# Another order for rank matmuls, key transposes, scores and masks in a chunked attention stage

### What does this kernel compute?

```python
q = _phi((x @ W_Q.T).reshape(b, t, H, DK))      # H = 8 heads, DK = 64
k = _phi((x @ W_K.T).reshape(b, t, H, DK))      # _phi(u) = elu(u) + 1
v = (x @ W_V.T).reshape(b, t, H, DK)
def step(carry, inp):                           # over t
    S = g4 * S + einsum('bhi,bhj->bhij', kt, vt)
    z = g3 * z + kt
    num = einsum('bhij,bhi->bhj', S, qt)
    den = sum(z * qt, axis=-1, keepdims=True) + EPS
    return ((S, z), num / den)
...
gate = sigmoid(x @ W_g_w.T + W_g_b)
return (outputs * gate) @ W_O.T
...
x = _layernorm(x + attention(x))
# router of the expert layer
probs = softmax(x @ gate_w.T)
w, idx = top_k(probs, 2)
```

### What does the change do?

Three orders change. On TensorE the ranks of the chunk before leave the middle of the y transposes in `output` and stand ahead of the key transposes, the scores of b=0 go between the key transposes of b=0 and b=1, and the scores of b=2 go behind the first half of the values of b=1. On VectorE the mask of b=0 goes ahead of the key decay of b=1.

```diff
@@ output(c), TensorE
                         mm.then_inc(tr_full[k], 1)
-                        if b == 1 and c > 1:
-
-                            ranks(c - 1)
@@ one(c, s, first, last), TensorE
                         project(c, s, range(0 if first else 2, 2 * NM), first)
                         project_vg(c, s, 0)
+                    if c > 1:
+                        ranks(c - 1)
                     if not last:
                         turn_k(c, 0, first)
+                        scores(c, 0, first)
                         turn_k(c, 1, first)
-                        scores(c, 0, first)
                     if not first:
                         output(c)
@@
                     if not last:
-                        scores(c, 2, first)
                         turn_k(c, 2, first)
                         values(c, 1, 0, first)
+                        scores(c, 2, first)
                         project_vg(c, s, 2)
                         values(c, 1, 1, first)
@@ one(c, s, first, last), VectorE
                         add_gate_bias(c, 0, first)
                         decay_k(c, 0, first)
+                        mask(c, 0, first)
                         decay_k(c, 1, first)
-                        mask(c, 0, first)
                     if c > 1:
                         place(c - 1)
```

### Where does the old version spend its time?

The page is one execution under the profiler, slowest core; times in us unless marked ns, Lnnn a source line. Parts: engine busy times, 40 slices in busy tenths (PEclk is TensorE's granted clock), DMA queues, the critical chain, the costliest instruction groups (busy, mean ns, idle before and its releaser), DMA issues. The chain is left out here.

```text
span 1914.0 us, 31389 instructions
## 1 busy us (share of the span) xinstructions
PE 1748.8 (91%) x11050; PEld 1473.1 (77%) x11050; DVE 1365.7 (71%) x2912; ACT 813.7 (43%) x1361; POOL 1109.8 (58%) x877
## 2 busy tenths in 40 slices
PE   4999999999949999999999997698888886999997
PEld 3888888888949999999999997584555555666665
DVE  4676677767526666666666632859999999888884
ACT  4332333322236666666666511453444343343433
POOL 2444544553458898898898710102444443888886
PEclk9999999999969999999999999799999998999999
DMA  3001100113265656656656692410000000000000
GB/s 122 12 23 45 34 29 29 45 34 109 73 214 191 222 189 202 214 194 205 206 200 208 221 367 94 152 45 1 1 1 1 1 0 1 1 13 22 11 23 22
DMA packets 53567, 180.66 MB, mean 94 GB/s; under 512 B 7414, under 2 KB 27510, under 8 KB 38358
## 3 DMA queue, kind: packets, MB, share of 16 engines
q1 hardware_dynamic: 46982, 161.49, 25.5%
q0 software_dynamic: 6480, 17.83, 2.5%
HBM read 155.96 MB, written 24.42 MB: 94 GB/s over the span
## 5 line engine op out<-in xcount | busy, mean ns | idle before, releaser
L1737 POOL TENSOR_TENSOR up_lo<-up_raw,up_hi 128x1024 fp32r<-128x1024 f32 x120 | 284.0, 2395 | 9.7 <-ACT up_hi L1544 9.7
L1676 DVE SCALAR_TENSOR_TENSOR silu<-tanh,gate_ps 128x512 f32<-128x512 f32 x120 | 82.5, 687 | 132.7 <-ACT tanh L1590 132.7
L1454 PE MATMUL up_ps<-x_hi,up_hi 128*128 128x256 f32 x480 | 142.1, 296 | 9.2 <-DVE h_lo L1629 6.8
L1454 PE MATMUL gate_ps<-x_hi,up_hi 128*128 128x256 f32 x480 | 135.7, 283 | 7.0 <-issue 7.0
L2432 PE MATMUL out_ps<-v,keptT 128*128 128x256 f32 x512 | 124.6, 399 | 16.4 <-ACT keptT L2553 16.4
L1744 POOL TENSOR_TENSOR down_lo<-down_raw,down_hi 128x2048 fp32r<-128x2048 f32 x30 | 138.6, 4620 | 0.7
L1472 PE MATMUL y_ps<-down_hi,h_hi 128*128 128x256 f32 x480 | 138.5, 289 | 0.0
L1544 ACT CAST up_hi<-up_raw 128x1024 fp32r<-128x1024 f32 x120 | 127.0, 1060 | 25.1 <-DMA up_raw<-in_gupT 25.1
L1476 PE MATMUL y_ps<-down_hi,h_lo 128*128 128x256 f32 x480 | 135.6, 283 | 0.0
L1457 PE MATMUL up_ps<-x_hi,up_lo 128*128 128x256 f32 x480 | 135.6, 282 | 0.0
L1474 PE MATMUL y_ps<-down_lo,h_hi 128*128 128x256 f32 x480 | 135.4, 282 | 0.0
(11 more groups left out here) (398 smaller groups left out, 5308.0 us busy)
## 6 DMA issues: line engine op xcount, KB each, us to landing
up_raw<-in_gupT SPq DMA_DIRECT2D x66, 1024.0 KB, 5.5
down_raw<-in_downT SPq DMA_DIRECT2D x33, 1024.0 KB, 4.9
y_back<-by_token SPq DMA_DIRECT2D x8, 1024.0 KB, 5.4
xs<-dispatch SPq DMA_DIRECT2D x30, 260.0 KB, 2.8
up_one<-in_gupT SPq DMA_DIRECT2D x6, 1024.0 KB, 7.5
xT<-in_xT SPq DMA_DIRECT2D x8, 512.0 KB, 3.6
xin<-in_x SPq DMA_DIRECT2D x8, 512.0 KB, 3.6
up_two<-in_gupT SPq DMA_DIRECT2D x4, 1024.0 KB, 7.7
```

The lines of the kernel that those rows point to most:

```text
L1454: nc.tensor.matmul(out, up_hi[:, m, cols], x_hi[:, d, :], start=(d == 0), stop=False)
L1737: nc.gpsimd.tensor_tensor(up_lo[:, tiles, :], up_raw[:, n * G * PIECE:(n + 1) * G * PIECE].rearrange("p (m n) -> p m n", m=G), up_hi[:, ti ...
```

### How long did it take before?

| | |
|---|---|
| median of 3 runs | 1916.11 us (1915.85 to 1917.07) |
| the profiled execution | 1916.11 us, span 1914.0 us |
| busy over the span: PE | 1748.8 us (91%) |
| DVE | 1365.7 us (71%) |
| POOL | 1109.8 us (58%) |
| ACT | 813.7 us (43%) |
| PE busy in 200 to 280 us | 78.43 of 80 us, granted clock 1.00 |

### What was predicted before the run?

TensorE was taken to set the pace, with VectorE waiting for it. A 2.5 us later output product in each of rounds 2 to 7 gave 15 us: 1916.1 + 15 = 1931 us, range 1922 to 1936.

### What happened to the run time?

Slower: a run takes 1.2% more time than it did.

The changed kernel took 1939.08 us (1936.74 to 1940.72, 4 runs) against 1916.28 us: ratio 1.0116, interval 1.0100 to 1.0133, slower by 22.8 us (1.2%) where 15 was forecast, and outside the range that ended at 1936. In the profiled executions the spans are 1936.6 and 1914.0 us. The granted clock of TensorE over the whole span is 0.977 after and 0.976 before.

What follows compares the result with a forecast made beforehand.

Steps and rivals of the forecast that it cites:

- Two waits on banks: Each round, TensorE idles 1.0 us before the rank matmuls (pj1) and 1.2 us before the y transposes of b=1 (tr1).
- ScalarE's copy of yT: In the y transposes, TensorE loses another 0.4 us to the yT copy of b=1.
- the stretch to the output product: The output product starts near 268.4 instead of 265.88: 2.5 us, paid by rounds 2 to 7, 15 us.
- the chain from the key transposes of b=0: Keys 0 to 263.36, scores to 264.5, mask to 265.85, decay to 266.5, before the y transposes of b=1.
- The filler: Rank matmuls, 0.49 us in all, fill the second pair of y transposes' wait for ScalarE's copy.
- Scores of b=2: Moved behind values, they let VectorE skip up to 1.9 us of waiting; TensorE had no gap there, so nothing counted.
- The shift: After the output product, the delay is handed on whole, since each next step starts from TensorE.
- The smaller rounds: Round 1 pays about 1.2 us, round 0 may gain 1 us, the last round has neither bank wait.
- The strongest way to the other side: VectorE's chain, 1.9 us shorter in 7 rounds, reaches the project phase: 1916 - 13 = 1903 us; faster 0.05.

### Why the forecast named the main waits and fell short in size

**The main cause.** TensorE paces this stage with hardly a gap, and the new orders make it wait for PSUM banks that VectorE and ScalarE still read. A round grew from 58.2 to 61.6 us: 2.70 us up to the output product, 0.48 us around the scores of b=2 and 0.22 us at the values of b=3. The clock is not the cause: 0.977 of full speed was granted over the span after and 0.976 before. The three parts, each put into the kernel before alone, cost 11.0 us (ranks in front of the key transposes), 7.5 us (scores and mask of b=0 earlier) and 4.9 us (scores of b=2 later): 23.4 us together, against 22.8 us for the whole change. At the last output product, counted from the first key transpose, the parts are 9.4, 7.9 and 4.5 us late, 21.8 us together, and the whole change 21.9 us.

**Two waits on banks and their place: right.** The forecast said that the rank matmuls would wait for VectorE's bias addition in bank pj1, since they write where the gate projection lies. They wait 0.87 us in each of six rounds. Counted from the start of the gate projection, the key transposes came after 1.50 us before (259.95 to 261.45) and after 2.98 us now (267.35 to 270.33), 1.48 us later, of which 0.44 us are the ranks themselves. It also said that the y transposes of b=1 would wait 1.2 us for the key decay of b=1, which now stands behind 1.3 us of mask; they wait 1.04 us. And it gave 0.4 us for ScalarE's copy of yT; it is 0.33 us. Yet the stretch to the output product was forecast 2.5 us longer and is 2.70 us longer: over six rounds 1.2 us of the miss. What it had too short is the chain from the key transposes of b=0 over scores, mask and decay to the y transposes of b=1, 3.6 us in the forecast and 3.79 us in the trace (270.33 to 274.12): it let TensorE start at the end of the decay, and TensorE started 0.15 us behind it (273.97 and 274.12).

**The filler.** The forecast saw that the rank matmuls filled a wait for ScalarE's copy. With the ranks put behind the scores of b=0, where no bank holds them, the kernel is still 3.0 us slower: that is what the filler was worth, by itself. With the ranks ahead of the key transposes the trace is 9.4 us late at the last output product, so 6.4 us come with their place in front.

**Scores of b=2: the step that failed.** The forecast reasoned that TensorE ran there without a gap and counted nothing. With the scores of b=2 alone moved, the kernel took 4.9 us more, and its trace is 4.5 us late at the last output product. This is the largest term of the 7.8 us that the forecast was short; 1939.1 less 4.5 us, an estimate, is 1934.6 us and would lie inside the range.

A stretch without gaps can still hide a dependence: the scores, 1.09 us of work, had covered the time in which ScalarE copies the transposed rows out of tr0 and tr1. With them gone, the key transposes of b=2 follow the row transposes directly and want the bank that is just being read. Timeline of PE of the changed kernel:

```profile
290.56 1.04 PE L642 MATMUL tr<-ident,rows 128*128 128x128 f32 x8
291.83 0.66 PE L678 MATMUL tr<-ident,qk 128*128 128x128 f32 x4 [0.24 <-ACT x1T L829]
...
294.21 1.16 PE L692 MATMUL sc<-qk 64*128 64x128 f32 x16
295.30 0.50 PE L548 MATMUL pj<-wv_hi,xT_hi 128*128 128x512 f32 x1
```

From the row transposes to the projection it is 4.74 us, before 4.26: 0.48 us in each of seven rounds, 3.4 us. Of it 0.30 us come with the wait for x1T (1.27 us from row to key transposes, where scores had followed after 0.97), and about 0.18 us with the 64-row scores now entered behind the values (1.89 us from the values to the scores, against 1.71 from the values to the projection). With the key transposes of b=2 set between the values and the scores both were gone: the stretch took 4.29 us.

In the kernel before, TensorE's weight loads stood idle before the scores of b=2, which follow the row transposes there:

```profile
281.42 0.97 PEld L695 LDWEIGHTS sc<-qk 64*128 64x128 f32 x16 [0.17 <-issue]
```

The Trainium skill ("TensorEngine Tiling (Array Packing)", section "Key Properties") says that a change of tiling mode drains TensorE. The trace agrees that an entry into the 64-row scores leaves a gap, the 0.17 us of this row. How much of the 0.18 us behind the values is such a drain no run separates. Between the key transposes, entry and return together cost 0.06 us (2.12 us from the first key transpose to the first y transpose, against 2.06).

**The shift was not handed on evenly.** This step failed too: the forecast took every later step to follow TensorE. But VectorE and GpSimd shifted against each other, and one of VectorE's operations does not end before GpSimd has subtracted xT_hi from xT (2.4 us). The product of the router's exponentials with their reciprocal sums took 0.76 us before and 0.98 us after, and TensorE's start of the values of b=3 came about 0.2 us later in rounds 3 to 6 (2.38 instead of 2.16 us behind the first matmul of the next round's projection), 0.8 us in all. It comes with the scores of b=2: with these alone moved the product took 0.93 to 0.96 us in rounds 3 to 6 and the values came 2.33 to 2.36 us behind, while the ranks alone, or scores and mask of b=0 alone, left 0.75 to 0.78 and 2.15 to 2.18 us. In rounds 2 to 6 of all eight profiled kernels that distance is the product's duration and 1.40 us. When the key transposes of b=2 were put behind the values instead, the same product took 1.49 us and the kernel was 3.6 us slower though the wait for x1T was gone. Timelines of POOL and DVE of the changed kernel:

```profile
306.55 2.36 POOL L1256 TENSOR_TENSOR xT_lo<-xT,xT_hi 128x1024 fp32r<-128x1024 f32 x1
...
306.96 0.69 DVE L927 TENSOR_TENSOR gate_t<-pj,gate_b 128x512 f32<-128x512 f32 x1 [0.54 <-PE pj L550]
...
307.99 0.98 DVE L1030 TENSOR_TENSOR prob<-expl,two 128x32 f32<-128x32 f32 x1
```

The subtraction ends at 308.91 us, the product at 308.97. The bias addition, which reads one of its inputs from PSUM, ran beside the subtraction in its usual 0.69 us. The Trainium skill ("SBUF — State Buffer", section "SBUF: two separate sides") has VectorE and GpSimd share a port pair under an exclusive lock, which a VectorE operation with two SBUF inputs needs against a GpSimd operation that reads SBUF: the later one is blocked until the earlier one ends. The traces agree: the product, with both inputs in SBUF, ended about 0.05 us behind the subtraction in all 40 cases, five rounds of each of the eight kernels.

**The smaller rounds.** The forecast had round 1 pay 1.2 us up to its output product and the last round nothing; round 1 paid 1.17 us, and 0.4 us in the last round, where the ranks no longer fill the wait there either. Round 0 was to gain 1 us from the earlier mask; neither this nor round 1 was added to the 15 us. It gained 0.44 us up to the first values, and the later scores of b=2 took 0.36 us of that back. The terms add up: 6 x 2.70 and 1.17 us up to the output products, 7 x 0.48 and 0.36 us at the scores of b=2, 0.8 us at the values of b=3, 0.4 us in the last round, less 0.44 us: 21.8 us, where 21.9 us were measured up to the last output product.

**The strongest way to the other side** was that a shorter VectorE chain reaches the project phase. It did not: TensorE's wait for ScalarE there is 6.1 us before and after.

**What stays open.** 1.3 of the 22.6 us between the two profiled spans arise behind the last output product, in code that is the same. The run-to-run range of the changed kernel is 4 us and the parts' ranges are 2 to 5 us, so no cause is claimed. That GpSimd's subtraction ends later against TensorE comes with the moved scores of b=2; by which of the operations between the two is not shown.

### What carries over to other kernels?

Before work is moved out of a place where the pacing engine has no gap, ask which release it was covering: the trace shows no wait there exactly because that work fills it. For each piece that moves forward, look up who last reads the bank that it writes, and when; a small matmul placed right behind the product that shares its bank pays the whole reader's latency in every round (here 0.87 us of idle TensorE). An order of two operations on an engine that has time to spare matters as soon as one of them frees a bank for the engine that is full.

### What did the runs show of the hardware?

With the scores of b=0 moved on TensorE only, a wait of 2.07 us in round 0 was followed by a granted clock of 0.62, 0.50 (the 1.2 GHz level), 0.50 and 0.67 in the four microseconds from 44 us on, while the kernel before, with a wait of 1.47 us in the same place, stayed at 1.00: with 0.6 us of added wait the round took 2.4 us more. This is one profiled execution of each. And a 128x32 product on VectorE, of 0.19 us in the rounds without a GpSimd subtraction beside it, took 0.72 to 1.50 us beside one, by when that one ended.
